# Token blocks walk the 16 result columns forwards and backwards by turns; three weight tiles stay in the ring between blocks

**Profiler page.** One profiled execution on the slowest core, in us unless ns is written; L12 is line 12 of the kernel. 1 busy time (PEld: TensorE's weight loads), 2 busy tenths in 40 slices (PEclk: granted clock), 3 DMA queues, 4 the chain that ended last, 5 costly groups with the idle time before them and its releaser, 6 DMA issues.

```text
span 5163.4 us, 75202 instructions; the slowest of 8 cores (5133.9 to 5163.4 us)
## 1 busy us (share of the span) xinstructions
PE 4951.6 (96%) x24456; PEld 2317.3 (45%) x24456; DVE 2805.0 (54%) x3801; ACT 1728.3 (33%) x1898; POOL 73.1 (1%) x142
## 2 busy tenths in 40 slices
PE   5999798899999999999999999999999999999999
PEld 2444343344444444444444444444444444444444
DVE  5666376566666666666656666566444444444000
ACT  4555200233333333433334433443333333333000
POOL 0000000000000000000000000000000000000000
PEclk9999899999999999999999999999999999999999
DMA  7666436556565656565633343333655855755765
GB/s 210 188 185 190 136 67 101 116 119 136 111 137 112 126 123 128 116 126 120 120 98 95 86 105 88 86 92 129 202 178 182 259 178 182 245 174 172 228 181 149
DMA packets 288520, 745.45 MB, mean 144 GB/s; under 512 B 60816, under 2 KB 122512, under 8 KB 243856
## 3 DMA queue, kind: packets, MB, share of 16 engines
q1 hardware_dynamic: 268272, 606.41, 38.3%
q0 software_dynamic: 19872, 134.23, 17.1%
HBM read 778.27 MB, written 142.61 MB: 178 GB/s over the span
## 4 chain that ended last, share of the span: by engine, by line
PE 91%; DMA 4%; DVE 3%; issue 1%; ACT 1%; SPq 0%; DVEq 0%; ACTq 0%
PE bank L649 22%; PE bank L628 19%; PE bank L618 19%; PE bank L583 9%; PE bank L568 9%; PE bank L493 4%; PE bank L502 4%; PE bank L542 3%; DMA ring<-wdo_b 2%; DMA q_d<-qst 1%; PE bank L477 1%; DVE rinv L819 1%; DMA xbuf<-xb 1%; DMA xn<-xn_d 1%; ACT xnfm L918 0%
## 5 line engine op out<-in xcount | busy, mean ns | idle before, releaser
L963 ACT ACTIVATE esb<-bank,c_shift 128x1024 bf16<-128x1024 f32 (+3 forms) x1280 | 1261.0, 985 | 2350.2 <-PE bank L568 1905.7
L800 DVE TENSOR_TENSOR acc<-acc,esb 128x1024 f32<-128x1024 f32 (+3 forms) x1216 | 1282.4, 1055 | 663.8 <-ACT esb L963 596.7
L649 PE MATMUL bank<-slot,ring 128*128 128x512 bf16 x5632 | 1285.2, 380 | 20.1 <-DMA ring<-wdo_b 20.1
L618 PE MATMUL bank<-xn,ring 128*128 128x512 bf16 x4608 | 1113.4, 380 | 8.8 <-DVE qst L704 8.8
L628 PE MATMUL bank<-xn,ring 128*128 128x512 bf16 x4608 | 1113.8, 380 | 0.0
L649 PEld LDWEIGHTS bank<-slot,ring 128*128 128x128 bf16 x5632 | 551.4, 98 | 677.5 <-issue 31.3
L583 PE MATMUL bank<-esb,kvr 128*128 128x512 bf16 (+3 forms) x2560 | 680.5, 347 | 24.7 <-DVE esb L786 24.6
L568 PE MATMUL bank<-qt,kvr 128*128 128x512 bf16 (+3 forms) x2560 | 681.3, 348 | 12.7 <-DMA kvr<-kv_d 12.7
L618 PEld LDWEIGHTS bank<-xn,ring 128*128 128x128 bf16 x4608 | 449.4, 98 | 524.4 <-issue 13.1
L628 PEld LDWEIGHTS bank<-xn,ring 128*128 128x128 bf16 x4608 | 449.8, 98 | 518.5 <-issue 3.8
L568 PEld LDWEIGHTS bank<-qt,kvr 128*128 128x128 bf16 x2560 | 250.9, 98 | 316.5 <-issue 15.6
(11 more groups left out here) (64 smaller groups left out, 1623.8 us busy)
## 6 DMA issues: line engine op xcount, KB each, us to landing
kvr<-kv_d SPq DMA_DIRECT2D x640, 256.0 KB, 3.7
ring<-wdo_b SPq DMA_DIRECT2D x128, 1024.0 KB, 6.2
ring<-wgu POOLq DMA_DIRECT2D x72, 1024.0 KB, 11.2
xbuf<-xb SPq DMA_DIRECT2D x64, 1024.0 KB, 6.6
ring<-wdo_b SPq DMA_DIRECT2D x64, 768.0 KB, 5.3
slot<-act_d SPq DMA_DIRECT2D x44, 1024.0 KB, 14.9
act_d<-ao SPq DMA_DIRECT2D x288, 128.0 KB, 3.2
wdo_b<-wdo POOLq DMA_DIRECT2D x32, 1024.0 KB, 19.7
```

Source lines behind the costliest of these rows:

```text
L618: mm = e.matmul(psG[n % 2], ring[w % NRING][:, c * 128:(c + 1) * 128], xn[blk][:, c * 512:(c + 1) * 512], start=(c == 0), stop=(c == NCH - 1))
L649: mm = e.matmul(psG[j % 2], ring[w % NRING][:, (i - lo_c) * 128:(i - lo_c + 1) * 128], slots[g % NSLOTS][:, (i % 8) * 512:(i % 8) * 512 + ...
L800: e.tensor_tensor(pair(acc, a), pair(acc, a), pair(esb[s % 3], a), ADD).then_inc(s_sum, 1)
L963: e.activation(pair(esb[s % 3], a), view(psS, c0, [(512, 2), (1, 512 - c0)]), AF.Exp, bias=c_shift[:, :], scale=SCALE).then_inc(s_exp, 1)
```

**Timings so far.**

| what | value |
|---|---|
| median of 3 runs | 5166.99 us (5162.93 to 5423.84) |
| profiled execution, its own time | 5164.9 us |
| its span (slowest core, 5) | 5163.4 us; all cores 5133.9 to 5163.4 us |
| PE busy | 4951.6 us, 96% |
| DVE busy / ACT busy | 2805.0 us, 54% / 1728.3 us, 33% |
| L649, matmuls of stage 4 | x5632, 1285.2 us busy; idle before 20.1 us, ended by DMA ring<-wdo_b |
| stage 4 matmuls, first and last start | 3613.1 us, 5159.1 us |
| ring<-wdo_b loads | x128 of 1024 KB, 6.2 us to landing; x64 of 768 KB, 5.3 us |
| slot<-act_d loads | x44 of 1024 KB, 14.9 us to landing |
| mean granted PE clock, core 5 | 0.989 |

**Computes.**

```python
def _mlp(x, gw, uw, dw):
    g = x @ gw.T
    u = x @ uw.T
    return g * sigmoid(g) * u @ dw.T

xn = layernorm(x)
q, k, v = rope(xn @ Wq), rope(xn @ Wk), xn @ Wv          # 16 heads, 4 key/value heads
attn = softmax(q @ k.T * scale + causal) @ v
shared = _mlp(xn, sh_gate, sh_up, sh_down)               # inner size 8192
routed = _mlp(xn, r_gate, r_up, r_down) * comb_w         # inner size 1024
y = x + attn @ Wo + shared + routed
```

**Patch.** Blocks 1 and 3 go over the columns from 15 to 0, blocks 0 and 2 from 0 to 15, so two blocks that follow each other have the column at their seam in common. Tiles are numbered so that the first column of a block has the numbers of the last column of the block before; those three tiles are loaded once and freed after their second use. The loads of `xr` (the residual), the stores of `yt` and the order of weight tiles follow the new order of columns. The number of tiles in stage 4 falls from 192 to 183. The matmuls, their count and the chunk loads are as they were.

```diff
+    def column(j):
+        blk, d = divmod(j, 16)
+        return 15 - d if blk % 2 else d
+
+    def tile_of(j, p):
+        return NK + 3 * (j - j // 16) + p
+
+    last_use = {tile_of(j, p): (j, p) for j in range(16 * NB) for p in range(3)}
+    column_of = {tile_of(j, 0): column(j) for j in range(16 * NB)}
+
     def tile_end(w):
         if w < NK:
             return up_end(NB * w + NB - 1)
-        j, p = divmod(w - NK, 3)
+        j, p = last_use[w]
         return down_end(j) - NDC + PIECES[p][1]
 
-    NTILES = NK + 48 * NB
+    NTILES = tile_of(16 * NB - 1, 2) + 1
...
         if w < NK:
             e.wait_ge(s_u, NB * (w + 1))
         else:
-            j, p = divmod(w - NK, 3)
+            j, p = last_use[w]
             e.wait_ge(s_dn, products(j, PIECES[p][1] - 1))
...
                 if kind == "w":
-                    j, p = divmod(i - NK, 3)
-                    d, (lo_c, hi_c) = j % 16, PIECES[p]
+                    t = i - NK
+                    d, (lo_c, hi_c) = column_of[i - t % 3], PIECES[t % 3]
                     tile_used(e, i - NRING)
-                    if j < 16:
-                        t = i - NK
+                    if t < 48:
                         e.wait_ge(s_prep[t % 4], 16 * (t // 4 + 1))
...
                 elif kind == "xr":
-                    blk, d = i // 16, i % 16
+                    blk, d = i // 16, column(i)
...
                 else:
-                    blk, d = i // 16, i % 16
+                    blk, d = i // 16, column(i)
                     e.wait_ge(s_ev, i + 1)
...
                 for i in range(NDC):
                     p = [q for q in range(3) if PIECES[q][0] <= i][-1]
                     lo_c, hi_c = PIECES[p]
-                    w = NK + 3 * j + p
+                    w = tile_of(j, p)
```

**Predicted.** Stage 4 was taken as bound by PE, pausing only at three seams for weight tiles. Idle of 20.1 us plus 9.2 us of clock, 29 us off 5167 us, less 2 us for a remaining wait, gave 5140 us, range 5127 to 5160 us.

**After the run.** The kernel now needs 0.54% less time.

The kernel became faster by half a per cent: the ratio of its time to that of the kernel before is 0.9946, with a 95% interval of 0.9931 to 0.9962, or 28 us of 5165. It took 5135.8 to 5138.2 us. (Executions in which the cores of a die ran at a lower clock are left out of every comparison, and where the traced one was such, only its other die is read.) In the profiled executions the span of the slowest core fell from 5163.4 to 5134.8 us, by 28.6 us.

What follows compares the result with a forecast made beforehand.

Steps and rivals of the forecast that it cites:

- All 20.1 us of idle time would go: Stage 4, three seams: PE's pauses for weight tiles, 20.1 us in all, vanish as three tiles per seam (2.8 MB) fall away.
- 2 us for a wait that stays: Stage 4: an allowance of 2 us, taken off the forecast gain, for some wait that remains after the change.
- 9.2 us of clock would come back: Stage 4, stretches with and behind the pauses: PE's clock of 0.92 to 0.98 returns to 1.00, giving 9.2 us.
- The sum: Whole kernel: idle and clock gains make 29 us off 5167 us; with 2 us held back, 5140 us.
- a DMA share of 0.97 to 0.99 at a seam: Seams of stage 4: DMA engines are full there and nowhere else, at 312 to 322 GB/s, against 0.75 busy elsewhere.
- 11 chunks: Each seam of stage 4: 11 chunks are requested on top of the usual tiles, taking some 36 us at 320 GB/s.
- two columns, over 40 us: Behind each seam: PE has two columns, over 40 us, before needing a tile requested behind the chunks, which take some 36 us.
- the next column's first tile being in the ring ahead of the chunks: Each seam: this tile and the seam's own are in the ring before chunks are requested, so all 20.1 us of idle go.
- The way to be slower: Behind each seam: one free buffer bunches reloads with chunks; PE waits twice for 6.1 us, loses 18 us of clock; 5193 us.

**Why the prediction was right.**

**The main cause.** At a seam, the passage from one token block to the next, the DMA engines have more to bring than fits into the time (weight tiles, and 7 to 11 chunks of 1 MB of activations), and PE stood still until late loads landed; the three tiles of a seam that are no longer read again take 2.9 MB out of that queue, and every pause goes. Stage 4 fell to 1516.7 us on each core, from 1527.4 to 1546.0 us. With the three tiles kept but the same bytes loaded to nowhere by POOL, the stage took 1528.2 us in the mean and the kernel stood at 0.9986 of the time before; with all tiles loaded but four chunks (4 MB) asked for later at the first two seams, the waits there fell to at most 1.5 us on the cores read, and those of 2.9 to 4.6 us at the third, where the edit changes nothing, stayed; with the tiles kept and the next tile's request moved back behind the chunks, the kernel kept the full gain, 0.9946.

**All 20.1 us of idle time would go.** They did, on core 5 and on all others. The reason given, 2.9 MB less in a queue that moves 320 GB/s, is 9 us a seam, against pauses of 6.1, 9.1 and 4.8 us: it fits. Of the 20.1 us, 8.6 were waits for tiles that are no longer loaded at all; the other 11.5 us were for the tile behind the chunks, which lands sooner in a shorter queue (22.0 us after its request in place of 32.9 at the second seam, with that request left behind the chunks). I had allowed 2 us for a wait that stays; none stayed.

**9.2 us of clock would come back.** On core 5 the stage was 29.3 us longer than 1516.7, and 20.1 of it was idle: 9.2 us remain. I had summed 9.2 us from granted clocks of two decimals, which fixes such a sum to about 1 us, so the match to the tenth is luck. That the clock falls because of the pause, and not because the DMA engines are full, is read from the windows view of core 5 before the change, around its second seam:

```profile
4450.00:4460.00 10.00, 10.00 (x51) 4.81 (x50) 5.58 (x9) 3.15 (x4) 0.00 (x0) 1.00 0.97 326
4460.00:4468.00 8.00, 8.00 (x46) 4.13 (x45) 2.49 (x8) 1.63 (x3) 0.00 (x0) 1.00 1.02 346
4468.00:4473.00 5.00, 1.23 (x7) 0.48 (x5) 2.38 (x4) 1.11 (x1) 0.00 (x0) 0.90 0.97 301
4473.00:4481.00 8.00, 8.00 (x33) 3.33 (x31) 3.35 (x1) 1.84 (x2) 0.00 (x0) 0.85 1.00 316
4481.00:4487.00 6.00, 0.64 (x3) 0.14 (x2) 3.56 (x5) 0.38 (x1) 0.00 (x0) 0.89 0.99 303
4487.00:4500.00 13.00, 13.00 (x49) 5.38 (x48) 3.25 (x3) 3.34 (x3) 0.00 (x0) 0.79 0.97 302
4500.00:4510.00 10.00, 10.00 (x48) 4.52 (x47) 4.10 (x4) 3.34 (x3) 0.00 (x0) 1.00 0.64 251
```

With the DMA share at 0.97 and 1.02 and PE busy, the clock is 1.00. It falls only once PE has stood still, and is lowest (0.79) in the 13 us after the second pause. Shorter stretches behind the two pauses show its two levels, 1.2 GHz (0.50) and 2.4 GHz (1.00), at one DMA share:

```profile
4473.00:4475.00 2.00, 2.00 (x6) 0.72 (x5) 0.00 (x0) 0.00 (x0) 0.00 (x0) 0.50 1.04 332
4477.00:4479.00 2.00, 2.00 (x11) 0.88 (x9) 1.35 (x1) 0.93 (x1) 0.00 (x0) 1.00 1.02 315
4487.00:4489.00 2.00, 2.00 (x6) 0.76 (x5) 0.00 (x0) 0.00 (x0) 0.00 (x0) 0.50 0.97 357
```

Single matmuls took up to 634 ns there, against at most 380 ns in the kernel after. By the Trainium skill, "TensorE: Matmul & The Clock Gate", What's actually happening, the clock is halved after idleness and given back with activity; this trace agrees.

**The sum.** 20.1 and 9.2 us less 2, off 5167 us, gave 5140 us; the executions took 5135.8 to 5138.2 us, and the ratio's 28 us is within 1 us of the 27 us forecast. Part of that closeness is luck: the slowest core lost 29.3 us of its stage, the slowest core after the change is another one that enters the stage 0.8 us later, and the 2 us allowed for a wait were not needed.

**Steps that were not right though the sum held.** I took a DMA share of 0.97 to 0.99 at a seam as the sign of the trouble: after the change it is 0.98 and 0.99 at the first two seams and costs nothing. What counts is when the queue empties. I gave each seam 11 chunks; the third seam has 7, as the trace of before already showed (7 chunk loads from 4831.9 us on). I gave PE two columns, over 40 us, before it needs a weight tile that was asked for behind the chunks, and left out the chunks themselves and the key/value tiles of the attention steps, which stand in the same queue and are needed sooner: with the bytes put back as loads by POOL, 11.2 of core 0's 14.3 idle us were waits for these. And I leaned on the next column's first tile being in the ring ahead of the chunks; asked for behind them again, it landed after 22.0 us in place of 32.9 (second seam, core 5) and PE did not wait. That step was true and, with the bytes gone, needless.

**The way to be slower** was that reloads behind the seam bunch with the chunks, 5193 us. It did not happen: the first tile asked for behind the seam is needed a column later, and no core waited for it.

**What to carry to other kernels.**

Where two phases meet, add up what the DMA engines must bring there and when it has to be there. 2.9 MB out of a full queue at each of three seams, 1.2% of all traffic, gave 28 us, because all of it lay where PE was waiting; 4 MB of loads that were not needed for another 16 columns stood in the same queue at two seams, and asking for them later, an edit of two lines, took away 16.6 of the stage's 22.4 us of loss on the cores read. When blocks are walked forwards and backwards by turns, the data at the turn is already on the chip.

Count a pause of PE with what follows it: on the eight cores before the change the stage lost 1.28 to 1.54 us for each idle microsecond (25.9 for 20.2 on core 1, 29.3 for 20.1 on core 5, 18.8 for 12.2 on core 0), the surplus being clock.

**What the runs showed of the hardware.**

Copies within DRAM cost PE more here than loads of the same bytes into SBUF: with 8.65 MB of such copies added, the cores stood idle for 21.0 to 33.8 us in stage 4, with the same bytes loaded into SBUF by POOL for 1.9 to 14.3 us, and with the loads by SP of the kernel before for 8.2 to 20.2 us. The loads by POOL were also issued by another engine and one by one, and the tiles were held in the two runs and not before, so how much of this is the kind of copy was not taken apart.

Loads that POOL issues delay those of SP: the chunks, issued by SP, took 20.2 us to landing in the median of that run's page (core 0), against 13.5 us on the same core with the change alone. The Trainium skill, "DMA: Bandwidth & Descriptors", Issuing engines are not separate DMA queues, states that transfers of all issuing engines run on the same 16 DMA engines and interleave; this run agrees.

A full queue also holds up the engine that issues: SP spent 6.1 us on the request behind the chunks at the second seam, where most of its tile requests take 0.3 us, which puts off every request behind it. This may be why the tile behind the seam, with the bytes gone and its request still behind the chunks, landed 10.9 us sooner, where the bytes alone give 5.6 us (an estimate, 1.8 MB at 320 GB/s); it was not tested by itself.

A short pause need not cost clock: on core 4 of the run with POOL's loads PE waited once, for 1.9 us, no matmul took more than 379 ns, and the stage was 1518.7 us, that is 1516.7 and the pause. On core 5 of the run that asks for four chunks later, pauses of 1.5 and 3.5 us left the granted clock at 1.00, and the stage was 1522.0 us; on core 0 before the change the 5 us behind a pause of 3.5 us had a granted clock of 0.66, so this cannot be counted on.
